# Moving the late source-row gathers of a graph kernel: five groups into the small stage, seven spread singly between scatters

### What is the reference?

```python
edge_index = jnp.stack([src, dst])
# in layer 0:
src, dst = (edge_index[0], edge_index[1])
rel_t = last_update[src] - t
rel_t_enc = jnp.cos(rel_t[:, None] * w_time + b_time)
edge_attr = jnp.concatenate([msg, rel_t_enc], axis=-1)
q = (x @ W_q + b_q).reshape(n, H, C)[dst]
k = (x @ W_k + b_k)[src].reshape(-1, H, C)
v = (x @ W_v + b_v)[src].reshape(-1, H, C)
# then
x = _layernorm(x + layer0), _layernorm(x + layer1), _layernorm(x + layer2), _layernorm(x + layer3)
```

### Which lines change?

The set of groups whose source rows are gathered late shrinks from 16 to 12, so 37 groups are gathered in the counting stage instead of 33. The first five late groups, 0 to 4, are gathered by GpSimd in the small stage, straight into the five buffers; the memset of the buffers moves there from the ranking stage. The other seven (11, 17, 23, 29, 35, 41, 47) are gathered in the ranking stage, one gather behind each of four successive groups of scatters.

```diff
--- before.py
+++ after.py
@@ -273,7 +273,9 @@
             low_of = sb("low_of", [P, TILES, P], BF16, st)
             hot_hi = sb("hot_hi", [P, 2, 8, HI + 1], BF16, st)
             BX = 6
-            EARLY = [g for g in range(GROUPS) if g % 3 != 2]
+            BUF = 5
+            LATE = list(range(BUF)) + list(range(2 * BUF + 1, GROUPS, 6))
+            EARLY = [g for g in range(GROUPS) if g not in LATE]
             lane_i = sb("lane_i", [P, 1], I32, st)
             hot_ready = signal("hot_ready")
             hot_used = signal("hot_used")
@@ -389,6 +391,8 @@
                 retire([(xs0_in[h], K * len(range(h, len(EARLY), BX))), (xs0_out[h], len(range(h, len(EARLY), BX)))])
 
 
+            row = sb("row", [P, BUF, K, ROW], F32, st)
+            late_in = [signal(f"late_in{h}", 16, "pool_queue") for h in range(BUF)]
             total = sb("total", [P, HI], F32, st)
             upto_hi = sb("upto_hi", [P, HI], F32, st)
             ones_hi = sb("ones_hi", [P, HI], F32, st)
@@ -398,6 +402,14 @@
             tail = sb("tail", [P, HI], F32, st)
             has = sb("has", [P, HI], F32, st)
             tab = sb("tab", [P, 4, P, 2], F32, st)
+            def gather_late(pool, g, k):
+
+                t = g * K + k
+                pool.indirect_dma_start(
+                    out=row[:, g % BUF, k, D:2 * D + 1], out_offset=None, in_=a["x_vec"][:, :],
+                    in_offset=bass.IndirectOffsetOnAxis(ap=node_i[:, 1, t:t + 1], axis=0),
+                    bounds_check=N - 1, oob_is_err=False).then_inc(late_in[g % BUF].sem, 16)
+
             CH = [(c, min(P, HI - c * P)) for c in range(4)]
             ps = ExitStack()
             with ps, nc.Block() as block:
@@ -425,10 +437,19 @@
                         mm = pe.transpose(tr_ps[0][0:w, chunk(c)], tail[:, c * P:c * P + w], ident[:, :])
                     mm.then_inc(turned.sem, 1)
 
+                @block.gpsimd
+                def _(pool):
+                    pool.wait_ge(consts.sem, consts.at(1))
+                    for g in range(BUF):
+                        for k in range(K):
+                            gather_late(pool, g, k)
+
                 @block.vector
                 def _(dve):
+                    dve.memset(row[:, :, :, :], 0.0).then_inc(steps_v.one(), 1)
                     dve.memset(ones_hi[:, :], 1.0).then_inc(steps_v.one(), 1)
                     settled(dve)
+                    dve.sem_inc(consts.sem, 1)
 
                     dve.wait_ge(turned.sem, turned.at(1))
                     dve.tensor_copy(total[:, :], tot_ps[:, 0:HI]).then_inc(steps_v.one(), 1)
@@ -467,13 +488,11 @@
                             dve.tensor_copy(tab[0:w, c, :, s], tr_ps[s][0:w, chunk(c)]).then_inc(steps_v.one(), 1)
                     settled(dve)
                     dve.sem_inc(results.sem, 1)
-            for s, n in ((once_out, 4), (turned, 3), (turned_out, 1), (results, 1)):
+            for s, n in ((once_out, 4), (turned, 3), (turned_out, 1), (results, 1), (consts, 1)):
                 s.spent(n)
 
 
 
-            BUF = 5
-            row = sb("row", [P, BUF, K, ROW], F32, st)
             lo_t = sb("lo_t", [P, 3, P], F32, st)
             run = sb("run", [P, 3, HI], F32, st)
             junk = sb("junk", [P, 2, HI], F32, st)
@@ -490,7 +509,6 @@
             base_read, rank_read, placed = signal("base_read"), signal("rank_read"), signal("placed")
             rows_in = [signal(f"rows_in{h}", 16) for h in range(BUF)]
             scattered = [signal(f"scattered{h}", 16, "pool_queue") for h in range(BUF)]
-            late_in = [signal(f"late_in{h}", 16, "pool_queue") for h in range(BUF)]
             ps = ExitStack()
             with ps, nc.Block() as block:
                 t_ps = [bank(ps, f"t_ps{s}", BF16) for s in range(2)]
@@ -505,20 +523,19 @@
 
                 def loaded(g):
 
-                    return sum((n % 3 != 2) + len(parts(n)) for n in range(g % BUF, g + 1, BUF))
+                    return sum((n not in LATE) + len(parts(n)) for n in range(g % BUF, g + 1, BUF))
 
                 def late(g):
 
-                    return K * len([n for n in range(g % BUF, g + 1, BUF) if n % 3 == 2])
+                    return K * len([n for n in range(g % BUF, g + 1, BUF) if n in LATE])
 
                 @block.sync
                 def _(sp):
-                    sp.wait_ge(consts.sem, consts.at(1))
                     for g in range(GROUPS):
                         h = g % BUF
                         if g >= BUF:
                             sp.wait_ge(scattered[h].sem, scattered[h].at((g // BUF) * K))
-                        if g % 3 != 2:
+                        if g not in LATE:
                             sp.dma_start(row[:, h, :, D:2 * D + 1], rows_of(xs0_d, g)).then_inc(rows_in[h].sem, 16)
                         for p0, p1 in parts(g):
                             rows = bass.AP(msg.tensor, (p0 * TILES + g * K) * D, [[TILES * D, p1 - p0], [D, K], [1, D]])
@@ -528,42 +545,26 @@
 
                 @block.gpsimd
                 def _(pool):
-                    pool.wait_ge(consts.sem, consts.at(1))
-
-                    def gather_late(g):
-
-                        if g >= BUF:
-                            pool.wait_ge(scattered[g % BUF].sem, scattered[g % BUF].at((g // BUF) * K))
-                        for k in range(K):
-                            t = g * K + k
-                            pool.indirect_dma_start(
-                                out=row[:, g % BUF, k, D:2 * D + 1], out_offset=None, in_=a["x_vec"][:, :],
-                                in_offset=bass.IndirectOffsetOnAxis(ap=node_i[:, 1, t:t + 1], axis=0),
-                                bounds_check=N - 1, oob_is_err=False).then_inc(late_in[g % BUF].sem, 16)
-
-                    gather_late(2)
                     for g in range(GROUPS):
                         h = g % BUF
-                        if g % 3 == 2 and g + 3 < GROUPS:
-                            gather_late(g + 3)
                         pool.wait_ge(placed.sem, placed.at(g + 1))
                         pool.wait_ge(rows_in[h].sem, rows_in[h].at(loaded(g)))
-                        if g % 3 == 2:
+                        if g in LATE:
                             pool.wait_ge(late_in[h].sem, late_in[h].at(late(g)))
                         for k in range(K):
                             pool.indirect_dma_start(
                                 out=rows_d[:, :], out_offset=bass.IndirectOffsetOnAxis(ap=slot_i[:, h, k:k + 1], axis=0),
                                 in_=row[:, h, k, :], in_offset=None,
                                 bounds_check=SLOTS - 1, oob_is_err=False).then_inc(scattered[h].sem, 16)
+                        for k in range(K):
+                            if g + K - k in LATE and g + K - k >= BUF:
+                                pool.wait_ge(scattered[(g + K - k) % BUF].sem, scattered[(g + K - k) % BUF].at(((g + K - k) // BUF) * K))
+                                gather_late(pool, g + K - k, k)
                     for h in range(BUF):
                         pool.wait_ge(scattered[h].sem, scattered[h].at(len(range(h, GROUPS, BUF)) * K))
 
                 @block.vector
                 def _(dve):
-                    dve.memset(row[:, :, :, :], 0.0).then_inc(steps_v.one(), 1)
-                    settled(dve)
-                    dve.sem_inc(consts.sem, 1)
-
                     def hot(t):
 
                         if t >= 8:
@@ -659,7 +660,6 @@
                         act.copy(run[:, t % 3, :], run_ps[:, 0:HI]).then_inc(run_ready.sem, 1)
                         act.wait_ge(hot_t.sem, hot_t.at(t + 1))
                         act.copy(lo_t[:, t % 3, :], t_ps[t % 2][:, 0:P]).then_inc(lo_ready.sem, 1)
-            consts.spent(1)
             turned.spent(1)
             retire([(s, TILES) for s in (hot_ready, along, based, base_read, rank_read, hot_t, run_ready, lo_ready, accrued)])
             retire([(hot_used, 0), (placed, GROUPS), (spread_col, GROUPS)])
```

### Where does the old version spend its time?

One profiled execution on the slowest core, in us unless ns is written; L12 is line 12 of the kernel. 1 busy time (PEld: TensorE's weight loads), 2 busy tenths in 40 slices (PEclk: granted clock), 3 DMA queues, 4 the chain that ended last, 5 costly groups with the idle time before them and its releaser, 6 DMA issues. The chain is left out here.

```text
span 3725.2 us, 57765 instructions
## 1 busy us (share of the span) xinstructions
PE 2615.7 (70%) x14819; PEld 1964.4 (53%) x14819; DVE 2758.7 (74%) x7978; ACT 1956.9 (53%) x5767; POOL 2067.2 (55%) x1978
## 2 busy tenths in 40 slices
PE   4558874699947677779578877777768857777531
PEld 1124442466535555557466656655557757776430
DVE  8989995444479799999656667779868858878542
ACT  0003331477612466669656767768867747876110
POOL 5537775577200233334377577767737767730776
PEclk6659997799979888889799889977879979988555
DMA  2234555777469644433366567777768879943321
GB/s 68 77 82 138 152 148 128 201 247 244 150 183 316 203 137 134 133 117 92 97 183 203 190 223 239 227 225 243 240 189 267 268 224 280 287 148 114 96 87 44
DMA packets 521870, 653.96 MB, mean 176 GB/s; under 512 B 99208, under 2 KB 292294, under 8 KB 521544
## 3 DMA queue, kind: packets, MB, share of 16 engines
q1 hardware_dynamic: 455688, 549.38, 47.2%
q0 software_dynamic: 65856, 100.90, 10.0%
HBM read 436.87 MB, written 241.92 MB: 182 GB/s over the span
## 5 line engine op out<-in xcount | busy, mean ns | idle before, releaser
L1619 POOL DMA_INDIRECT look<-table_d,ids x196 | 196.9, 1005 | 631.3 <-DVEq L1595 586.6
L1944 POOL DMA_INDIRECT xg_c<-r_d,src_row x392 | 415.4, 1060 | 168.5 <-issue 116.2
L2702 POOL DMA_INDIRECT out<-x_f,out_row x196 | 202.6, 1034 | 175.5 <-DVE x_f L2768 116.6
L1944 POOL DMA_INDIRECT xg_c<-x1d_d,src_row x196 | 218.5, 1115 | 104.7 <-issue 59.4
L1944 POOL DMA_INDIRECT xg_c<-x2d_d,src_row x196 | 200.9, 1025 | 112.7 <-issue 59.5
L929 POOL DMA_INDIRECT xd<-in_x,ids x196 | 218.9, 1117 | 70.0 <-issue 51.8
L1944 POOL DMA_INDIRECT xg_c<-g1d_d,src_row x196 | 202.9, 1035 | 78.9 <-issue 59.1
L554 POOL DMA_INDIRECT rows_d<-row,slot_i x196 | 203.2, 1037 | 69.0 <-issue 52.8
L2058 ACT ACTIVATE term_c<-xg_c,scale 128x128 f32<-128x128 f32 x392 | 125.2, 392 | 181.5 <-DMA xg_c<-x1d_d,src_row 109.0
L1963 DVE TENSOR_TENSOR_SCAN agg_t_c<-flags_c,agg_t_c,term_t_c 128x512 f32<-128x512 bf16 x96 | 122.7, 1279 | 105.4 <-ACT term_t_c L2042 67.5
L327 POOL DMA_INDIRECT xs<-in_x_vec,node_i x132 | 131.8, 998 | 101.6 <-DVE hot_hi L363 63.5
(11 more groups left out here) (482 smaller groups left out, 9107.9 us busy)
## 6 DMA issues: line engine op xcount, KB each, us to landing
flags_c<-cont_d SPq DMA_DIRECT2D x245, 128.0 KB
xm<-rows_d SPq DMA_DIRECT2D x49, 512.0 KB
m_d<-m_c SPq DMA_DIRECT2D x98, 256.0 KB, 3.8
r_d<-r_c SPq DMA_DIRECT2D x98, 256.0 KB
m_in_c<-m_d SPq DMA_DIRECT2D x98, 256.0 KB
e_c<-rows_d SPq DMA_DIRECT2D x98, 256.0 KB
x_f<-in_x SPq DMA_DIRECT2D x67, 256.0 KB
out<-x_f SPq DMA_DIRECT2D x67, 256.0 KB
```

The costliest lines, as they stand in the source:

```text
L1619: pool.indirect_dma_start(out=look[:, t, :], out_offset=None, in_=table_d[:, :], in_offset=bass.IndirectOffsetOnAxis(ap=ids[:, 0, t:t + 1] ...
L1944: pool.indirect_dma_start(out=xg[:, s, k, :], out_offset=None, in_=table, in_offset=bass.IndirectOffsetOnAxis(ap=src_row[:, t:t + 1], axis=0),
L2702: pool.indirect_dma_start(out=out[:, :], out_offset=bass.IndirectOffsetOnAxis(ap=out_row[:, t:t + 1], axis=0), in_=x4[:, n % SF, k, :], in ...
```

### How long did it take before?

| | |
|---|---|
| Time, median of 3 runs | 3727.82 us (3727.36 to 3727.97) |
| The profiled execution's own time | 3727.3 us |
| Span of the profile | 3725.2 us |
| Busy share, TensorE / VectorE / ScalarE / GpSimd | 70% / 74% / 53% / 55% |
| Counting stage (17 to 242 us), VectorE / GpSimd busy | 222.4 / 131.8 us |
| Small stage (242 to 262 us), VectorE / GpSimd busy | 10.6 / 0.0 us |
| Ranking stage (268 to 612 us), VectorE / GpSimd busy | 315.8 / 259.3 us |
| Ranking stage's end (612 to 646 us), VectorE / GpSimd busy | 0.0 / 11.9 us |

### Did it help?

The edit hardly moved the run time (+0.39%).

| | before | after |
|---|---|---|
| Median of 11 runs each | 3727.97 us (3719.41 to 3736.92) | 3743.28 us (3738.73 to 3747.06) |
| Ratio, after to before | | 1.0039 (95%: 1.0029 to 1.0049) |
| Span of the profiled execution | 3725.2 us | 3739.1 us |

The change makes the kernel slower by 0.39%, about 15 us. The forecast was 3723 us with a range from 3709 to 3729 us.

A forecast was written before the change was run, and what follows sets the result against it. The prediction took SyncE's weight-load issue, last to end at 642.2 us, to bound the ranking stage. Loads 14 us earlier and a start 10 us later sum to -4 us: 3723.5 us, predicted as 3723 us, 8 times in 10 between 3709 and 3729 us.

The forecast's parts named there:

- likeliest case: Small stage: its end waits for the 20 gathers, so VectorE's work starts near 277.8 us instead of 267.4 us, costing 10.4 us.
- The rival that the stage would not wait for queued gathers: Small stage: its end does not wait, the start moves 2.5 us earlier and the time is 3711 us; chance a quarter.
- VectorE runs from the first colb to the last slot_i, 343 us: Ranking stage: VectorE works without a real wait, 7.0 us a group, and GpSimd follows it after the change.
- the weight loads would start 14 us earlier against a fixed start of the stage: End of ranking stage: with group 43 placed at 575 us, SyncE's weight loads start at 584 to 586 us, 14 us earlier.
- strongest way to slower: Gathers hold the small stage 10 us; weight loads, slowed by scatters beside them, end no earlier against the stage's start: 3738 us.
- Gathers hidden in the counting stage: Counting stage: the 16 extra early gathers fit under VectorE.

### Why was the prediction wrong?

**The main cause of the measured +15 us is the 20 gathers in the small stage, whose end waits for them.** They put off the ranking stage's start from 267.4 to 282.4 us. With the same gathers issued at the start of the ranking stage, and nothing else undone, the stage starts at 265.7 us and the kernel is at 0.9994 of the time before (0.9978 to 1.0010) in place of 1.0039. Not all of that is the start: in that kernel VectorE's part of the stage, from its first copy to the last `slot_i` (the edges' slots), is also 6.3 us shorter, and the tail, from there to the next stage's first load, 3.3 us shorter.

The prediction had this mechanism as its likeliest case, with one chance in four against it, but priced it at 10.4 us. It measured 15.0 us. The 4.6 us more lie in three places: the first gather began at 252.7 us in place of 250.5 us, since VectorE came to the memset ahead of it 1.9 us later than to its first work in that stage before (TensorE came only 0.9 us later); the 20 gathers took 26.9 us in place of 26.2 us, the first of them 1.67 us; and 2.8 us passed between the last gather's end (279.6 us) and VectorE's first copy in place of 1.1 us. The rival that the stage would not wait for queued gathers, priced at 3711 us, is refuted.

**The step that failed is "VectorE runs from the first colb to the last slot_i, 343 us", taken as fixed.** It became 354.2 us, 11.5 us that the sum did not have. The comparison `hot_hi`, which VectorE makes four times a group, went from a mean of 437 to 500 ns. Sorted by how far behind the start of a GpSimd transfer instruction they begin, the 0.5 to 0.7 us class held 17 of the 196 `hot_hi` before and 80 after, and all but one of the `hot_hi` of over 0.5 us are in it. They take 0.55 to 0.62 us in the mean, the others about 0.42 us. Before, GpSimd was the busier engine and ran behind with its own rhythm, a transfer each 1.3 us, and collisions were few. With 36 gathers less it catches up, starts each group's scatters at one fixed distance from VectorE's signal, 0.8 us after the end of `slot_i`, and the fixed distance is a bad one: 1.7 `hot_hi` of four are hit in the mean.

The trace of before had the sign: from group 6 on nearly all groups took VectorE 6.8 to 7.0 us, while GpSimd fell behind by up to 19 us, but groups 1 to 5, in which it was at most 4.5 us behind and twice waited for VectorE, took 7.0 to 7.8 us and held 9 of the 17 slow `hot_hi`. The prediction took the average of 7.0. Groups 11, 28 and 47 were long too (7.2 to 7.9 us), with GpSimd 6 to 13 us behind, and held the other 8, so it is the position within a transfer that decides, and waiting for VectorE only makes it the same in each group. A kernel that only makes GpSimd wait for one more signal, so that scatters start 0.7 us later, has a mean `hot_hi` of 430 ns and a VectorE part of 340.6 us; its ratio is 1.0023 (1.0008 to 1.0038), so of the 13.6 us some 6 us show in the total, and the intervals overlap. TensorE's clock is no cause: the granted clock in this stretch was 0.98 before and 0.96 after, and the VectorE operation that waits for TensorE's `a_ps` idles 3.7 us in place of 2.6 us.

The Trainium skill's page "SBUF — State Buffer", section "Who interferes with whom", has the pair of engines: GpSimd and a VectorE instruction in a 2-port mode share one pair of ports, `tensor_scalar` can be such an instruction, and the second to start is said to be blocked until the first has ended. The trace agrees on who collides and differs on how long: GpSimd's instruction lasts 1.0 us, but VectorE is held for some 0.2 us (at most 0.26 us), and only when it begins 0.5 to 0.7 us into it. That the shared ports are the cause is the page's account; the runs here show the position and the price. They also show the opposite order: in the kernel before, the 31 GpSimd instructions with a `hot_hi` that began 0.2 to 0.3 us behind theirs took 1.19 us in the mean, in place of 0.99 us, and that `hot_hi` was not held. As an estimate from these two positions, GpSimd and VectorE exclude each other only for some 0.2 us in the second half of GpSimd's instruction, and whoever is there first goes on. It does not explain a third position: 38 GpSimd instructions with a `hot_hi` that began 0.1 to 0.2 us ahead of them took 1.12 us.

**That the weight loads would start 14 us earlier against a fixed start of the stage, and the end come 14 us earlier with them, failed as well, for the most part through the step above.** SyncE issued them from 612.1 us in place of 599.7 us. Against the stage's start that is 2.6 us earlier; against the last `slot_i`, which moved by 26.5 us, it is 14.2 us earlier, as worked out for a VectorE part that stays as it was. But the end of the stage came only 8.1 us earlier against the last `slot_i`, which is 3.4 us later against the stage's start. The late gather of group 47, issued at 630.3 us among those loads, held GpSimd for 13.1 us, and its last scatter then ended behind the last weight load, at 654.5 us. With that one gather moved to the counting stage the wait is gone, the tail falls from 30.2 to 25.0 us, and the weight loads set the end again. In the total that edit brought nothing by itself (ratio 1.0040, 1.0027 to 1.0053), so it is a detail and not the cause.

The prediction's strongest way to slower, 3738 us, came nearest in number. Its outcome is there, an end that does not come earlier against the stage's start, but not its reason: beside the scatters the weight loads were issued in 40.0 us, before in 42.5 us. A longer VectorE part and the late gather took the gain.

The Trainium skill's page "DMA: Bandwidth & Descriptors", section "Queues, rings and completion order", says that each transfer engine takes turns between its queues, a packet at a time. By that rule a gather need not stand behind the whole backlog of the other queue. Here the gather still took 13 us from its end on GpSimd, with the transfer engines 69% busy from 627 to 646 us.

**Gathers hidden in the counting stage, as forecast, cost little:** 148 instead of 132 fit under VectorE, and TensorE began the next stage's work 0.9 us later. That fewer late gathers are worth something was also right: with the five gathers out of the small stage, no late group 47 and the later start of the scatters, the kernel reaches 0.9959 (0.9943 to 0.9976) of the time before. VectorE's part is 343.2 us there, as it was, and the tail is 13.0 us shorter than before, close to the 14 us of the forecast.

The direction was wrong because two terms were missing or too small on one side: +15.0 and +11.5 us against -8.1 us, where the forecast had +10.4 and 0 against -14. The measured three add up to 18.4 us in the traces. The rest of the two traces differs by 4.5 us the other way, which is scatter, so that they differ by 13.9 us as a whole and the medians by 15.3 us. The forecast's own sum, -14 + 10 from 3727.8 us, gives 3723.8 and not 3723.5 us, which changes nothing.

What stays open: the next stage's first load comes 6 to 7 us after the last weight load's issue in three kernels where GpSimd is done some 12 us or more earlier (before, with group 47 gathered early, and with all three edits), but 11 to 12 us after GpSimd's last scatter in the two where that comes last. In the kernel with the later scatters it comes 11.0 us after the last load's issue and 15.1 us after the last scatter, which fits neither. No run took this apart, and the 6 us that the later scatters return in the total are less than the 14 us by which that kernel's trace is shorter there.

### What carries over to other kernels?

Before moving an engine's transfers into a short stage, put their whole issue time (here 20 x 1.3 us) against that stage's length, since in this kernel the stage's end waited for the queued work although nobody needed its data yet. When an engine that ran behind is relieved, it can fall into step with the one that feeds it, as here: look in the old trace for groups where it was close behind, and take the group time from there. Where two engines disturb each other at one position, moving one of them can give the time back; here 0.7 us did.

### What did the runs show of the hardware that was not expected?

A VectorE `tensor_scalar` (128x391, f32 to bf16, both in SBUF) that starts 0.5 to 0.7 us after the start of a GpSimd indirect transfer of 1.0 us takes 0.55 to 0.62 us in the mean in place of 0.42 us; at other distances it takes its normal time. The small copy `row<-given` (128x20) shows the same, up to 0.42 us in place of 0.17 us. Where the `tensor_scalar` starts 0.2 to 0.3 us behind, GpSimd's instruction is the longer one, 1.19 us in the mean in place of 0.99 us (31 instructions of the kernel before).

In the changed kernel GpSimd waited 2.4 to 2.5 us for the last gather of each of the first six late groups of the ranking stage, and 13.1 us for that of group 47, which stood beside the 49 weight loads of another queue (0.5 to 64 KB each). With the five gathers moved to the ranking stage it was 11.7 us, with the later scatters 9.2 us. No run took the weight loads away from beside it, so that they are what holds it is argued and not shown.
